# A cross-attention kernel on eight cores: the second batch's queries projected before the first scores

### What is the reference?

```python
enc, ca = ctx[:, :124, :], ctx[:, 124:, :]
query, keyt, valt = x @ Wq, enc @ Wk, enc @ Wv
hs = mha(query, keyt, valt)                       # A: 128 queries, 124 keys
ca_q1 = einsum('btc,th->bch', ca, Wq_ca)[:, at, :]  # 128 of 192 rows
ca_hs1 = mha(ca_q1, x, x)                         # B: 128 queries, 128 keys
ca_hs2 = mha(ca_hs1 @ Wq, ca @ Wk_ca, ca @ Wv_ca)  # C: 4 keys
out = (hs + ca_hs2) @ Wout + b_out + x
```

### Which lines change?

- The second batch's query projection stands before scores_B(0), where eight warm-up matmuls stood, and writes to bank r1 instead of r0. Its transposes stand after keys_behind_wq, instead of after apply_probs_B(0).
- xT[1] is loaded before the first context. GpSimd rounds it and splits it, then splits the first context; ScalarE and VectorE did the rounding and the context's split before.
- The last chunk of wq is loaded in its lower 64 rows only, and VectorE makes its copy in the upper 64.
- VectorE's query stacking is cut in four steps; for batches 1 to 3 three of them stand ahead of the first scores of A and the last behind the masks of k2. The key parts of batch 1 stand between the key weights and the value weights.
- ScalarE's order in batch 0: the exponentials of B come first, the rounding of the second context, the middle values, v2 and wout behind them.
- The last rows of v2 go to another part of a_bank instead of r1.

```diff
@@ -330,6 +340,7 @@
         c_span = {0: slice(0, 1), 1: slice(1, B)}


+        q_bank = [m.r0, m.r1] + [m.r0] * (B - 2)
         p3T_bank = [m.a_bank] * (B - 2) + [m.s_bank[0]] * 2
@@ -339,12 +350,14 @@

             sp.dma_start(m.xT[:, 0, :, :], xT[0]).then_inc(s.xT_loaded[0], 16)
             for k in range(NX):
-                sp.dma_start(m.wq[:, k, :], wq[:, k, :]).then_inc(s.wq_loaded[k], 16)
+                rows = slice(0, 128 if k < NX - 1 else SLOT)
+                sp.dma_start(m.wq[rows, k, :], wq[rows, k, :]).then_inc(s.wq_loaded[k], 16)
             sp.dma_start(m.const[:, :], const).then_inc(s.const_loaded, 16)
             sp.wait_ge(s.c_zeroed, 1)
             for slot in range(2):
                 at = SLOT * slot + D
                 sp.dma_start(m.c_raw[at:at + NM * T, :, :], c_rows).then_inc(s.c_loaded, 16)
+            sp.dma_start(m.xT[:, 1, :, :], xT[1]).then_inc(s.xT_loaded[1], 16)
             sp.dma_start(m.cT[:, 0, :, :], cT[0]).then_inc(s.cT_loaded[0], 16)
             sp.dma_start(m.wk[:, :, :], wk).then_inc(s.wk_loaded, 16)
             sp.dma_start(m.caT[:], caT).then_inc(s.ca_loaded, 16)
-            sp.dma_start(m.xT[:, 1, :, :], xT[1]).then_inc(s.xT_loaded[1], 16)
...
@@ -454,9 +466,19 @@
             pool.wait_ge(s.g_zeroed, 1)
             g.memset(m.wout_l[0:SLOT, NX - 1, :].bitcast(f32), 0.0).then_inc(s.wout_zeroed, 1)
             pool.wait_ge(s.wout_zeroed, 1)
-            split_x(1)
+            pool.wait_ge(s.xT_loaded[1], 16)
+            g.tensor_copy(m.x_h[:, 1, :, :], m.xT[:, 1, :, :]).then_inc(s.second_x_rounded, 1)
+            pool.wait_ge(s.second_x_rounded, 1)
+            g.tensor_tensor(m.x_l[:, 1, :, :], m.xT[:, 1, 0:NX - 1, :], m.x_h[:, 1, 0:NX - 1, :], ALU.subtract
+                            ).then_inc(s.second_x_split, 1)
+            pool.wait_ge(s.second_x_split, 1)
+            upper = m.x_h[SLOT:128, 1, NX - 1, :]
+            g.tensor_tensor(upper, m.xT[SLOT:128, 1, NX - 1, :], upper, ALU.subtract).then_inc(s.second_x_split, 1)
+            pool.wait_ge(s.second_x_split, 2)
+            split_context(0)
+            value_residue(0)
             split_context(1)
-            split_values(0)
+            low_values(0)
...
@@ -488,10 +511,13 @@
             def project_queries(b, chunks):

                 if 0 in chunks:
-                    pe.wait_ge(s.x_low, b + 1)
-                    pe.wait_ge(s.x_split, b + 1)
-                    wait(pe, s.v_copied, b)
-                last = split_chain(m.r0[:, 0:H + HT], lambda k: m.x_h[:, b, k, :], lambda k: m.x_l[:, b, k, :],
+                    if b == 1:
+                        pe.wait_ge(s.second_x_split, 2)
+                    else:
+                        pe.wait_ge(s.x_low, b)
+                        pe.wait_ge(s.x_split, b)
+                        pe.wait_ge(s.v_copied, b)
+                last = split_chain(q_bank[b][:, 0:H + HT], lambda k: m.x_h[:, b, k, :], lambda k: m.x_l[:, b, k, :],
                                    m.wq_h, m.wq_l, NX, chunks)
                 if NX - 1 in chunks:
                     last.then_inc(s.qm_made, 1)
...
@@ -505,6 +531,7 @@
                         keep_warm(WARM_BEFORE_CHUNK[k - 1])
                     pe.wait_ge(s.wq_rounded, k + 1)
                     if k == NX - 1:
+                        pe.wait_ge(s.wq_repeated, 1)
                         pe.wait_ge(s.x_split, 1)
...
@@ -544,20 +571,23 @@
             def transpose_queries(b):
                 pe.wait_ge(s.q_copied, b + 1)
                 pe.wait_ge(s.m_placed, b + 1)
+                if b == 1:
+                    pe.wait_ge(s.v_copied, 1)
...
-            def last_rows(n, w, bank):
+            def last_rows(n, w):

                 pe.wait_ge(s.ca_loaded, 32)
                 if n == 1:
                     pe.wait_ge(s.wvca_loaded, 16)
+                    pe.wait_ge(s.kv2_masked, NX)
...
@@ -724,7 +754,7 @@
             keep_warm(WARM_BEFORE_TRANSPOSES)
             pe.wait_ge(s.ident_made, 1)
             transpose_queries(0)
-            keep_warm(WARM_BEFORE_SCORES)
+            project_queries(1, range(NX))
             pe.wait_ge(s.ident_bf_made, 1)
...
@@ -744,22 +774,23 @@
                 scores_A(b, range(2))
                 transpose_maxima(b)
                 if b == 0:
-                    last_rows(1, m.wvca, m.r1)
+                    last_rows(1, m.wvca)
                     shifted_scores_B(b)
                     keys_behind_wq()
-                project_queries(b + 1, range(0, 1))
-                if b > 0:
+                    transpose_queries(1)
+                else:
+                    project_queries(b + 1, range(0, 1))
                     shifted_scores_B(b)
-                project_queries(b + 1, range(1, NX))
-                if b > 0:
+                    project_queries(b + 1, range(1, NX))
                     transpose_hs(b - 1)
                     transpose_probs_C(b - 1)
                 transpose_scores_A(b, 0)
                 if b == 0:
-                    pe.wait_ge(s.kv2_masked, 2 * NX)
+                    pe.wait_ge(s.q_copied, 2)
                     project_keys(1, 0, m.r1)
                 apply_probs_B(b)
-                transpose_queries(b + 1)
+                if b > 0:
+                    transpose_queries(b + 1)
                 transpose_scores_A(b, 1)
                 if b == 0:
...
@@ -876,7 +907,8 @@
             round_x(0)
             for k in range(NX):
                 act.wait_ge(s.wq_loaded[k], 16)
-                copy(m.wq_h[:, k, :], m.wq[:, k, :], s.wq_rounded, scale=SCALE)
+                rows = slice(0, 128 if k < NX - 1 else SLOT)
+                copy(m.wq_h[rows, k, :], m.wq[rows, k, :], s.wq_rounded, scale=SCALE)
             high_key_parts(0)
             middle_key_parts(0)
             copy_q(0)
@@ -888,16 +920,15 @@
                 copy(m.wk_h[:, :, heads, 0:D],
                      m.wk[:, :, :].rearrange("p k (h d) -> p k h d", h=HEADS)[:, :, heads, :], s.wk_rounded)
             copy_queries(0)
+            high_key_parts(1)
             act.wait_ge(s.wv_loaded, 16)
             for k in range(NC):
                 copy(m.wv_h[:, k, :], m.wv[:, k, :], s.wv_rounded)
+            middle_key_parts(1)
+            copy_q(1)
+            place_key_parts(1)
             copy_keys(0, 0, m.t_bank[0])
             copy_keys(0, 1, m.t_bank[1])
-            round_x(1)
-            round_context(1)
-            act.wait_ge(s.wout_loaded, 16)
-            copy(m.wout_h[:, 0:NX - 1, :], m.wout[:, 0:NX - 1, :], s.wout_rounded)
-            copy(m.wout_h[:, NX - 1, :], m.wout[:, NX - 1, :], s.wout_rounded)

             def exp_C(b):
...
@@ -934,24 +965,23 @@
                 copy_values(b)
                 if b > 0:
                     exp_C(b - 1)
-                else:
+                    middle_values(b)
+                exp_B(b, 0)
+                exp_B(b, 1)
+                if b == 0:
+                    round_context(1)
+                    middle_values(b)
                     round_v2()
-                middle_values(b)
-                if b == 0:
-                    exp_B(0, 0)
-                    exp_B(0, 1)
-                if b > 0:
-                    exp_B(b, 0)
-                    exp_B(b, 1)
-                high_key_parts(b + 1)
-                if b == 0:
+                    act.wait_ge(s.wout_loaded, 16)
+                    copy(m.wout_h[:, 0:NX - 1, :], m.wout[:, 0:NX - 1, :], s.wout_rounded)
+                    copy(m.wout_h[:, NX - 1, :], m.wout[:, NX - 1, :], s.wout_rounded)
                     place_g()
                 else:
+                    high_key_parts(b + 1)
                     round_hs(b - 1)
-                middle_key_parts(b + 1)
-                copy_q(b + 1)
-                place_key_parts(b + 1)
-                if b > 0:
+                    middle_key_parts(b + 1)
+                    copy_q(b + 1)
+                    place_key_parts(b + 1)
                     copy_probs_C(b - 1)
...
@@ -1006,24 +1036,28 @@

             low_part(m.wq, m.wq_h, m.wq_l, NX, s.wq_rounded, s.wq_split, SCALE, range(NX - 1))

+            def high_queries(n):
+                dve.wait_ge(s.c_loaded, 32)
+                v.tensor_copy(m.c_hi[:, c_span[n], :], m.c_raw[:, c_span[n], :]).then_inc(s.c_hi_made, 1)
+
...
@@ -1193,19 +1227,25 @@
                     v.scalar_tensor_tensor(l[rows, chunks, :], w[rows, chunks, :], 1.0, h[rows, chunks, :],
                                            ALU.mult, ALU.subtract).then_inc(split, 1)

+            dve.wait_ge(s.wq_loaded[NX - 1], 16)
+            v.tensor_scalar(m.wq_h[SLOT:128, NX - 1, :], m.wq[0:SLOT, NX - 1, :], SCALE, None, ALU.mult
+                            ).then_inc(s.wq_repeated, 1)
             low_part(m.wq, m.wq_h, m.wq_l, NX, s.wq_rounded, s.wq_split, SCALE, range(NX - 1, NX))
+            high_queries(0)
+            query_residue(0)
             key_residue(0)
             low_key_part(0)
+            middle_queries(0)
```

(80 more changed lines are left out.)

### What does the profiler show before the change?

How to read it: one execution, slowest core, us unless ns; L and a number is a source line. 1 busy time by engine, 2 the same in 40 slices (tenths; PEclk the granted TensorE clock), 3 DMA queues, 4 the chain that set the end, 5 groups by cost and what they waited for, 6 DMA issues and landing times.

```text
span 71.5 us, 1801 instructions; the slowest of 8 cores (70.7 to 71.5 us)
## 1 busy us (share of the span) xinstructions
PE 64.0 (90%) x655; PEld 54.2 (76%) x655; DVE 51.5 (72%) x142; ACT 41.0 (57%) x97; POOL 27.0 (38%) x47
## 2 busy tenths in 40 slices
PE   4999778599999995999999999999999998996940
PEld 3767354698999894989788997978997996993720
DVE  3063269994499995439999635999957899799950
ACT  5252386363059795995379953459990477823100
POOL 5995000004118600577560684453065476000000
PEclk9999999999999999999999999999999999999997
DMA  0977999999993000005019012000002000000022
GB/s 3 259 153 147 259 257 268 290 323 305 342 344 127 7 0 0 0 0 178 15 33 215 32 33 67 0 0 0 0 9 96 0 0 0 9 0 0 0 78 105
DMA packets 4608, 7.07 MB, mean 99 GB/s; under 512 B 840, under 2 KB 3016, under 8 KB 4600
## 3 DMA queue, kind: packets, MB, share of 16 engines
q1 hardware_dynamic: 4600, 6.96, 34.3%
HBM read 5.98 MB, written 0.98 MB: 97 GB/s over the span
## 4 chain that ended last, share of the span: by engine, by line
PE 54%; DVE 25%; DMA 7%; issue 4%; ACT 4%; SPq 2%; DVEq 0%
DMA wq<-in_wq 7%; PE s_bank L648 6%; PE r L482 5%; PE t_bank L657 4%; DVE maxA L1059 4%; PE a_bank L673 4%; PE b_bank L626 4%; PE r L548 3%; PE r L483 3%; PE b_bank L618 3%; DVE shift L1092 3%; PE a_bank L560 2%; PE r L485 2%; DVE wout_l L1193 2%; DVE c_res L1016 1%
## 5 line engine op out<-in xcount | busy, mean ns | idle before, releaser
L449 POOL TENSOR_TENSOR p_lo<-pA,p_hi 124x512 f16<-124x512 f32 x6 | 7.0, 1164 | 11.2 <-ACT p_hi L868 10.2
L476 PE MATMUL s_bank<-warm 128*128 128x256 bf16 x43 | 7.5, 335 | 1.0 <-DVE warm L986 1.0
L476 PEld LDWEIGHTS s_bank<-warm 128*128 128x128 bf16 x43 | 4.8, 119 | 2.5 <-DVE warm L986 1.0
L1059 DVE TENSOR_REDUCE maxB<-s_bank 128x4 f32<-128x512 f32 x8 | 5.3, 677 | 1.4 <-PE s_bank L587 1.3
L423 POOL TENSOR_TENSOR x_l<-xT,x_h 128x256 fp32r<-128x256 f32 x3 | 2.2, 736 | 10.7 <-ACT x_h L805 10.5
L1059 DVE TENSOR_REDUCE maxA<-s_bank 128x4 f32<-128x496 f32 x8 | 5.3, 665 | 1.2 <-PE s_bank L648 1.2
L648 PE MATMUL s_bank<-kT,qT 64*128 64x124 f32 x64 | 5.7, 284 | 0.0
L860 ACT ACTIVATE pB<-t_bank 128x512 f32<-128x512 f32 x8 | 4.3, 593 | 2.0 <-PE t_bank L605 2.0
L1092 DVE TENSOR_TENSOR shift<-s_bank,maxA 128x496 f32<-128x496 f32 x8 | 5.4, 672 | 0.0
L657 PE MATMUL t_bank<-ident,shift 128*124 128x128 f32 x32 | 4.9, 277 | 0.3 <-DVE shift L1092 0.3
L648 PEld LDWEIGHTS s_bank<-kT,qT 64*128 64x128 f32 x64 | 4.8, 187 | 0.3 <-issue 0.2
(11 more groups left out here) (192 smaller groups left out, 209.1 us busy)
## 6 DMA issues: line engine op xcount, KB each, us to landing
x<-in_x SPq DMA_DIRECT2D x4, 256.0 KB, 9.6
xT<-in_xT SPq DMA_DIRECT2D x4, 192.0 KB, 8.6
out<-y SPq DMA_DIRECT2D x4, 160.0 KB, 1.9
wq<-in_wq SPq DMA_DIRECT2D x3, 176.0 KB, 3.8
cT<-in_cT SPq DMA_DIRECT2D x2, 256.0 KB, 8.0
wqT<-in_wqT SPq DMA_DIRECT2D x1, 512.0 KB, 7.3
wout<-in_wout SPq DMA_DIRECT2D x1, 480.0 KB, 9.7
vw<-vw_parts SPq DMA_DIRECT2D x3, 160.0 KB, 3.1
```

Of the source, the lines that this page charges most:

```text
L449: g.tensor_tensor(m.p_lo[0:SE, u, :, :], m.pA[0:SE, u, :, :], m.p_hi[0:SE, u, :, :], ALU.subtract).then_inc(s.p_split, 1)
L476: mm(m.s_bank[0][:, 0:WARM_COLS], m.warm[:, :], m.warm[:, 0:1].to_broadcast([128, WARM_COLS]), start=True, stop=True)
L1059: v.tensor_reduce(dst, scores, AX.X, ALU.max).then_inc(sem, 1)
```

### What were the times without the change?

| | before |
|---|---|
| median of 3 runs | 73.72 us (73.35 to 73.88) |
| time of the profiled execution | 73.41 us |
| its span, slowest core (core 3) | 71.5 us |
| spans of the 8 cores | 70.7 to 71.5 us |
| mean granted TensorE clock, 8 cores | 0.993 to 1.000 |
| busy TensorE | 64.0 us (90%) |
| busy VectorE | 51.5 us (72%) |
| busy ScalarE | 41.0 us (57%) |
| busy GpSimd | 27.0 us (38%) |
| chain that ended last | PE 54%, DVE 25%, DMA 7%, issue 4%, ACT 4% |

### What happened to the run time?

Faster: a run takes 2.7% less time than it did.

| | before | changed |
|---|---|---|
| median of 5 runs | 73.72 us (73.35 to 74.19) | 71.82 us (71.36 to 73.26) |
| ratio, changed to before | | 0.9733, 95% interval 0.968 to 0.9787 |
| profiled execution, its span | 73.41 us, 71.5 us | 73.26 us, 71.4 us |
| a second profiled execution of the changed kernel, its span | | 71.55 us, 69.8 us |
| mean span of the 8 cores | 71.1 us | 69.3 us (second execution) |

The changed kernel is 1.9 us faster. In the first profiled execution one core (core 5) had a granted TensorE clock of 0.50 for 3.4 us and ended late. Its span is 69.4 us against 71.5.

A forecast was written before the change was run, and what follows sets the result against it. TensorE was taken to set the pace, with one stop before the second batch. Projection 1.48 plus wait 0.79 gave 2.3 us, minus 0.5 of costs: 1.8 us less, so 71.9 us, range 71.0 to 73.2.

The forecast's parts named there:

- the chances: For the whole kernel: 0.80 for faster, 0.13 for the same and 0.07 for slower.
- the costs: Before the first keys and in waits left: 0.4 us and 0.1 us, together 0.5 us off the gain.
- TensorE has one wait in the first batch, about 0.8 us: Between 24.00 and 28.50 us, TensorE waits for VectorE's query stacking, weight splits and low key part; 0.79 us should go.
- The projection of the second queries leaves the stretch, 1.48 us: Before the second batch's score transposes: moving this projection ahead of the first scores, replacing eight warm-up matmuls, saves 1.48 us.
- The two add up to 2.3 us: On the path into the second batch: projection and wait removed together, 1.48 + 0.79 = 2.3 us less.
- It costs 0.4 us at the front: Before the first keys: GpSimd prepares the second x, 2 us from landing, then splits the context; keys slip 0.4 us.
- Waits that are left, 0.1 us: An estimated allowance of 0.1 us for waits remaining after the change, taken off the gain.
- After that TensorE sets the pace, so the gain carries to the end: From the second batch on: TensorE sets the pace, so the 2.3 us won before it should last to the end.
- The way to the other side: Before the first scores: second x 1 us later, GpSimd's handover 2.5 us later than VectorE's, TensorE idle; 74.4 us.

### Why was the prediction right, and where its steps were off?

The forecast was 71.9 us, with 71.0 to 73.2 as its range; the kernel takes 71.82 us, and the chances had been put on faster. The main cause is that between the first keys and the second batch TensorE, which sets the pace there, has 1.94 us less to get through: 0.60 us of waiting and 1.34 us of projection. That the number came within 0.1 us is in part luck: the gain was put 0.36 us too high (2.3 against 1.94) and the costs 0.29 us too high (0.5 against 0.21 in the execution traced second), and the two errors cancel. Step by step:

**TensorE has one wait in the first batch, about 0.8 us, at the end of a VectorE chain that holds the stacking of the queries.** Right in kind, somewhat large in size. With only this stacking moved off VectorE's late chain, the kernel before went from 73.38 to 72.91 us (ratio 0.9931, 0.9886 to 0.9976), TensorE worked without a break, and the stretch from the first keys to the next batch's scores fell from 17.93 to 17.33 us in the mean. The 0.79 us had been read on one core, the slowest; over the eight cores the wait is 0.29 to 0.79 us, 0.55 in the mean, and its removal is worth 0.60. That the stacking had 2.7 us on VectorE's chain did not matter: behind a wait of 0.6 us no more than 0.6 us can be won, as TensorE's own work ends next.

**The projection of the second queries leaves the stretch, 1.48 us.** Right, a little large. The 1.48 us were the distance between two starts, with the slow first matmul in it. Run back to back, the eight matmuls hold TensorE 1.29 us (0.16 each), and the changed kernel passes the stretch in 15.99 us, 1.34 less than the one with the stacking alone. With the projection and the key parts that follow it put back late and all else left changed, seven of eight cores took 17.25 to 17.35 us.

**The two add up to 2.3 us.** The measured sum is 1.94 us in the mean; on core 3, where the terms were read, it is 2.2 to 2.3. But the prediction added them as if each could be had alone, and that step was not sound. With the projection early and the stacking late, the kernel took 76.2 to 78.8 us, slower than before (74.40 us on the same chip): VectorE came 2.86 us late with the split of Wout, and the clock fell to half on seven of eight cores. The projection is taken from a stretch that VectorE has to keep up with as well, and it does so only once the stacking has left its chain too.

**It costs 0.4 us at the front.** The size was fair, 0.21 us in one profiled execution of the changed kernel and 0.52 in the other (mean start of the keys 13.31 and 13.62 us, against 13.10). The reason given was only half of it. The prediction named the time that GpSimd needs from the landing of the second x, put at 2 us. It is 1.8 to 2.3 us from the start of the rounding, and TensorE waits for it on some cores, 0.92 us on core 7 of the second execution. The other half is that GpSimd's splits hold up VectorE's: in the timeline of the second execution, core 7, GpSimd and VectorE,

```profile
11.66 0.98 POOL L425 TENSOR_TENSOR c_l<-cT,c_h 128x256 fp32r<-128x256 f32 x1
12.72 0.73 POOL L429 TENSOR_TENSOR c_h<-cT,c_h 64x256 fp32r<-64x256 f32 x1
...
11.97 2.14 DVE L1214 SCALAR_TENSOR_TENSOR wk_l<-wk,wk_h 128x160 fp32r<-128x160 f32 x4
```

the four splits of the key weights, for which the first keys wait, take 2.14 us beside GpSimd's split of the context. On the kernel before, with GpSimd idle there, they took 1.02 on every core; this is the line of its core 3:

```profile
12.59 1.02 DVE L1180 SCALAR_TENSOR_TENSOR wk_l<-wk,wk_h 128x160 fp32r<-128x160 f32 x4
```

Over the cores of the changed kernel they take 1.01 to 2.14 us, and 1.01 only on cores where GpSimd was done before them. The projection's own place costs little: with it put back late, and the early load and GpSimd's splits kept, the keys started at 13.74 us in the mean, no earlier than in the changed kernel, though it was not taken beside it. What saves the front is that VectorE no longer splits the context itself (0.75 us before, with 0.61 us of stacking in its place), and that the projection falls mostly into TensorE's wait for these splits: with eight more warm-up matmuls (1.05 us) put behind it the keys started at 13.76 us in the mean, 0.14 and 0.45 us later than in the two executions of the changed kernel.

**Waits that are left, 0.1 us.** None: from the keys to the first scores of the second batch TensorE is without a break over 0.1 us on every core.

**After that TensorE sets the pace, so the gain carries to the end.** Right. The mean span fell by 1.8 us, where the start and the stretch together give 1.73.

**The way to the other side: the second x a microsecond later, 74.4 us.** It was the right danger at too high a price: 74.4 us is 0.7 more than before. With x loaded one place later in the queue GpSimd began on it 1.4 us later, the keys started 0.6 to 0.9 us later than in the changed kernel, and the time was 74.13 us beside 74.40 for before (ratio 0.9954, 0.9905 to 1.0003), no gain that could be told from none and no loss. The collision of the splits grew too: those of the key weights took 2.13 to 2.44 us on seven of eight cores. And part was not in the forecast at all: on two cores TensorE had stood idle 1.71 and 2.09 us ahead of the projection, its clock was at half as the keys began, and their stretch was 1.5 and 1.1 us longer. The same happened on one core of the changed kernel in its first profiled execution (1.68 us of waiting, the clock down to 0.50 behind it, 73.26 us). The slowest core sets the time; in the mean of the cores the span with x one place later was still 1.0 us under before.

### What carries over to other kernels?

When the stage is paced by one engine with a single wait in it, count two things apart: the wait, which is all that a shorter chain on another engine can give (0.6 us here, though 2.7 us of stacking were taken off), and the engine's own work, which has to be moved into a wait elsewhere to win more (1.3 us here). Read the wait on every core and not on the slowest alone (0.29 to 0.79 us here). Check the second engine's chain again after the first engine's work has been taken out; with the early projection but the late stacking this kernel was slower than before. Look also at which splits of VectorE and GpSimd will come to lie side by side: here they stretched one another. And work moved to an early place depends on an early load: one place later in the queue left no gain in the time that could be told from none, as TensorE first stood idle and then, on one or more cores, ran at half clock.

### What did the runs show of the hardware?

**VectorE's and GpSimd's splits hold each other up.** VectorE's c_st (128 x 384, both inputs in SBUF) took 0.61 us at 17.80 in the changed kernel, where GpSimd was idle, and 1.02 us in the kernel before, beside a GpSimd subtraction. The two long stacking steps of the kernel before, core 3, and what GpSimd did beside them:

```profile
22.88 0.82 POOL L433 TENSOR_TENSOR v_res<-v_nat,v_hi 124x320 f32<-124x320 f32 x1
23.10 1.01 DVE L1016 SCALAR_TENSOR_TENSOR c_res<-c_hi,const,c_raw 128x384 f32<-128x384 bf16 x1
...
24.28 0.86 POOL L436 TENSOR_TENSOR v_lo<-v_res,v_mid 124x320 bf16<-124x320 f32 x1 [0.58 <-ACT v_mid L805]
24.54 1.02 DVE L1021 SCALAR_TENSOR_TENSOR c_st<-c_mid,const,c_res 128x384 bf16<-128x384 bf16 x1
```

So about 0.4 us of each of the two went with GpSimd beside them. The small v_h split took 0.29 us in the kernel before and 1.24 us with the stacking put back late, where it began 0.06 us after GpSimd's p_lo (1.16 us) and ended 0.14 us after it. m_st, which reads PSUM, took 0.74 to 0.75 us with GpSimd at work beside it or idle. The Trainium skill, "SBUF — State Buffer", section "Who interferes with whom", says that a VectorE instruction with two SBUF inputs contends with a GpSimd instruction that reads SBUF, that the ports they share are an exclusive lock, and that the order of issue decides who blocks; the v_h split, which began second and ended second, agrees with that.

**A wait ahead of work can cost TensorE's clock.** The eight executions profiled have eight cores each, 64 in all. On 16 of these TensorE, once started, stood idle 1.65 us or more at a time, and on 11 of the 16 the granted clock went to 0.50, 1.2 GHz, during the wait or within 1.7 us behind it, for 3.4 to 13.7 us: behind 1.68 us in the changed kernel, 1.71 and 2.09 us with x one place later, 2.18 us with the late projection, and 1.85 to 2.87 us on seven cores with the late stacking. On the 48 cores whose waits were 1.58 us or less it never fell before the end. The length of the wait does not settle it: with the late stacking core 2 waited 2.86 us and kept 1.00, and with x one place later core 4 did after 1.87 us. Executions of the kernel before have cores with a lower clock too (a mean of 0.977 or less in 11 of 13 on one chip and 3 of 13 on another); none of these was traced, so whether a wait stood ahead of them is open. The Trainium skill, "TensorE: Matmul & The Clock Gate", section "What's actually happening", tells of a gate that goes by how busy TensorE has been lately, and lists two states, full and half rate; the levels seen here, 1.00 and 0.50, are those two.
